# Main loop of a perceiver kernel: the copy of the values out of their PSUM bank moves from VectorE to ScalarE

## The diff under test

ScalarE copies the values to `Vt` after the minimum has been signalled and before the exponential of the same tile, after it has waited as VectorE does for the weighted sums that read the same `Vt` buffer. VectorE no longer copies them.

```diff
@@ -1154,6 +1154,9 @@
             def exp_keys1(b, t):
                 n = tile_rows(t)
                 act.wait_ge(s["km_ready"], 1 + CT * b + t + 1)
+                act.wait_ge(s["pvg_done"], 1 + CT * b + max(t - 1, 0))
+                nc.scalar.copy(Vt[t % 2][0:n], vkbank[t % 2][0:n, 0:D])
+                act.wait_ge(s["km_ready"], 1 + CT * b + t + 1)
                 nc.scalar.activation(ek[t % 2][0:n], ek[t % 2][0:n], ACT.Exp).then_inc(s["e_ready"], 1)
 
             queries_high(0)
@@ -1482,7 +1485,6 @@
                 dve.wait_ge(s["vk_filled"], 1 + CT * b + t + 1)
                 dve.wait_ge(s["pvg_done"], 1 + CT * b + max(t - 1, 0))
                 nc.vector.tensor_scalar(ek[t % 2][0:n], vkbank[t % 2][0:n, D:2 * D], 0.0, None, ALU.min).then_inc(s["km_ready"], 1)
-                nc.vector.tensor_copy(Vt[t % 2][0:n], vkbank[t % 2][0:n, 0:D])
                 dve.wait_ge(s["e_ready"], 1 + CT * b + t + 1)
                 dve.wait_ge(s["accfk_done"], 1 + SUMS * b + (0 if t < 2 else max(t - 2, 1)))
 
```

## The computation

```python
# L0_xattn: 16 heads of 16
Q = query @ Wq.T + bq;  K = key_value @ Wk.T + bk;  V = key_value @ Wv.T + bv
attn = softmax(einsum('bhsd,bhtd->bhst', Q, K) / 4)
out0 = einsum('bhst,bhtd->bhsd', attn, V)        # then @ Wo.T + bo
# L1_xattn
k, v = split(kv @ Wkv.T)
k = where(k > 0, k + 1.0, exp(k))                # feature map
kv_summary = einsum('bhsd,bhse->bhde', k, v);  k_sum = k.sum(axis=-2)
```

## Where the time went without the edit

| | |
|---|---|
| median of 3 runs | 2255.43 us |
| lowest, highest | 2248.79, 2259.99 us |
| profiled execution: its time, its span | 2251.41 us, 2249.7 us |
| TensorE matmul busy (PE) | 1908.2 us, 85% |
| VectorE busy (DVE) | 1331.0 us, 59% |
| ScalarE busy (ACT) | 782.1 us, 35% |
| GpSimd busy (POOL) | 805.3 us, 36% |
| shares of the chain that ended last | PE 68%, DVE 12%, issue 9%, POOL 5%, ACT 3%, DMA 2% |
| granted TensorE clock, mean | 0.913 of full speed |

### Its profile

One profiled execution on the slowest core, in us unless ns is written; L12 is line 12 of the kernel. 1 busy time (PEld: TensorE's weight loads), 2 busy tenths in 40 slices (PEclk: granted clock), 3 DMA queues, 4 the chain that ended last, 5 costly groups with the idle time before them and its releaser, 6 DMA issues.

```text
span 2249.7 us, 37488 instructions
## 1 busy us (share of the span) xinstructions
PE 1908.2 (85%) x12790; PEld 1411.6 (63%) x12790; DVE 1331.0 (59%) x2515; ACT 782.1 (35%) x1411; POOL 805.3 (36%) x574
## 2 busy tenths in 40 slices
PE   5999999999999999999999998677976999950850
PEld 3777777777777777777777776435445666630740
DVE  5676766677677677677677676585146555560013
ACT  3445445445444444444444443021101222200210
POOL 3445445444454444553544543160010000026026
PEclk9999999999999999999999998888987999975875
DMA  6011111101011011011011001100020000032844
GB/s 232 20 41 38 38 40 40 47 30 58 29 38 50 29 48 40 29 48 40 29 48 40 29 11 42 45 1 1 0 94 1 1 1 1 1 106 74 255 149 105
DMA packets 51387, 110.54 MB, mean 49 GB/s; under 512 B 9463, under 2 KB 24412, under 8 KB 50702
## 3 DMA queue, kind: packets, MB, share of 16 engines
q1 hardware_dynamic: 42382, 95.38, 13.0%
q0 software_dynamic: 4608, 10.37, 1.8%
q10 hardware_dynamic: 4352, 4.20, 0.6%
HBM read 96.42 MB, written 15.73 MB: 50 GB/s over the span
## 4 chain that ended last, share of the span: by engine, by line
PE 68%; DVE 12%; issue 9%; POOL 5%; ACT 3%; DMA 2%; DVEq 0%; ACTq 0%; POOLq 0%; SPq 0%
PE psum L678 8%; PE psum L654 7%; PE psum L558 6%; PE psum L559 5%; PE psum L560 5%; PE psum L519 5%; PE psum L672 4%; PE psum L602 4%; PE psum L649 4%; PE psum L999 2%; DVE arena L1427 2%; PE psum L1063 2%; PE psum L865 2%; POOL gx_slots L2012 2%; DVE keys_parts L1466 2%
## 5 line engine op out<-in xcount | busy, mean ns | idle before, releaser
L1982 POOL TENSOR_TENSOR arena<-arena 128x1024 f32<-128x1024 f32 x144 | 348.1, 2417 | 167.9 <-ACT arena L1170 167.4
L1427 DVE TENSOR_REDUCE arena<-psum 128x1 f32<-128x512 f32 x400 | 270.1, 686 | 152.5 <-PE psum L602 146.4
L654 PE MATMUL psum<-q_hi,keys_parts 128*128 128x256 f32 (+1 forms) x832 | 291.7, 374 | 0.0
L1170 ACT ACTIVATE arena<-psum 128x512 f32<-128x512 f32 (+1 forms) x416 | 240.4, 595 | 127.4 <-PE psum L654 101.2
L1157 ACT ACTIVATE arena<-arena 128x256 f32<-128x256 f32 (+1 forms) x209 | 87.3, 418 | 523.9 <-DVE arena L1484 523.9
L678 PE MATMUL psum<-arena 128*128 128x256 f32 (+1 forms) x832 | 235.2, 405 | 0.0
L654 PE MATMUL psum<-q_lo,keys_parts 128*128 128x256 f32 (+1 forms) x832 | 213.6, 279 | 0.0
L602 PE MATMUL psum<-keys_parts,q_max 128*128 128x512 f32 (+1 forms) x528 | 198.3, 406 | 2.9 <-DVE arena L1427 2.6
L1971 POOL TENSOR_TENSOR arena<-arena 128x256 f32<-128x256 f32 (+1 forms) x176 | 129.2, 734 | 197.0 <-DVE arena L1489 194.8
L1466 DVE TENSOR_TENSOR keys_parts<-arena,keys_parts 64x512 fp32r<-64x512 f32 (+1 forms) x272 | 155.1, 570 | 67.7 <-ACT keys_parts L1120 63.7
L558 PE MATMUL psum<-w_hi,ctx_hi 128*128 128x512 f32 (+1 forms) x418 | 187.3, 448 | 3.0 <-ACT keys_parts L1120 3.0
(11 more groups left out here) (276 smaller groups left out, 3504.3 us busy)
## 6 DMA issues: line engine op xcount, KB each, us to landing
arena<-in_ctxT SPq DMA_DIRECT2D x48, 512.0 KB, 4.4
arena<-in_ctx SPq DMA_DIRECT2D x48, 512.0 KB, 3.6
arena<-in_w_gu SPq DMA_DIRECT2D x16, 768.0 KB, 8.4
arena<-in_w_dn SPq DMA_DIRECT2D x16, 384.0 KB, 7.1
gx_slots<-zeros SPq DMA_DIRECT2D x1, 4096.0 KB
arena<-gx_slots SPq DMA_DIRECT2D x16, 256.0 KB, 5.3
eo_slots<-arena ACTq DMA_DIRECT2D x16, 256.0 KB, 7.3
arena<-in_w_q SPq DMA_DIRECT2D x1, 2048.0 KB, 8.0
```

The source lines that it names most:

```text
L654: mm = nc.tensor.matmul(sbank[0:n, c, g * 4 * S:(g + 1) * 4 * S], keys_parts[:, 2 * c + g, t * P:t * P + n], part[:, 2 * c + g].rearrange( ...
L1170: nc.scalar.activation(PT[t % 2][0:n, c], sbank[0:n, c], ACT.Exp).then_inc(s["exp_done"], 1)
L1427: ins = nc.vector.tensor_reduce(maxq[:, u:u + 1, q], bank[:, 0:n], AX, ALU.max)
L1982: nc.gpsimd.tensor_tensor(accP[0:n], accP[0:n], PT[t % 2][0:n], ALU.add).then_inc(s["acc_done"], 1)
```

## Forecast, written ahead of the run

TensorE bounds most tiles but at a few places per batch waits for minimum, exponential, `fk`; 4 x 0.33 x 16 = 21 us gives 2276 us, less 2 us slack 2274 us, 0.8% slower, range 2258 to 2290 us.

## Measured

The kernel now needs 1.2% more time.

The changed kernel takes 2286.49 us (median of 4 runs, 2273.03 to 2294.05), the kernel before 2257.71 us beside it (4 runs, 2248.79 to 2266.56). The ratio is 1.0124, 95% interval 1.0092 to 1.0156: slower by 1.2%. The profiled execution took 2273.03 us, its span is 2270.9 us, 21.2 us more than the span before.

What follows compares the result with a forecast made beforehand.

Steps and rivals of the forecast that it cites:

- VectorE's copy had cost nothing: Main loop, VectorE: the copy runs beside the exponential, VectorE still idles 0.24 us, so removing it brings `fk` no nearer.
- The size of the moved copy: On ScalarE before the exponential: the copy holds ScalarE 0.33 us, making minimum to `fk` about 1.33 us in all tiles.
- The number of places: Four per batch can't absorb the copy: two next-key projections waiting for `fk`, two context high parts directly behind the exponential.
- The sum: Main loop: 4 x 0.33 x 16 = 21 us added, or 2276 us if nothing is absorbed.
- The 2 us taken off for slack between the places: Between some of the four places VectorE has a little slack; 2 us off 2276 us gives 2274 us.
- the counter-case: Main loop: maxima absorb the late high part, the clock rises from 0.913; time near 2260 us; chance within 0.5% 0.20.

## Looking back

### Why the prediction was right, and where its terms were off

**The main cause.** The copy, moved in front of ScalarE's exponential, makes the way from VectorE's minimum (of the keys with 0) through that exponential to VectorE's `fk` 0.27 to 0.39 us longer in every tile (0.27 us in most), and at five places of each batch this isn't absorbed, or not wholly. That makes 1.48 us a batch on average, and the main loop grew from 1322.9 to 1345.4 us. With ScalarE copying only at the tiles of those five places the loop took 1345.8 us; with ScalarE copying only at the seven other tiles, 1322.9 us; with two copies in front of each exponential, 1365.4 us. Stretches in which TensorE's clock is low, told below, take part in the averages of two of the places. The measured time rose from 2257.71 to 2286.49 us, a ratio of 1.0124 (1.0092 to 1.0156).

**That VectorE's copy had cost nothing: right.** The prediction read from the timeline that VectorE made the copy beside ScalarE's exponential and still idled 0.24 us for it. With the copy removed and none put in its place the loop took 1323.0 us, 0.1 us more than before. In the changed kernel VectorE has 70 us less work and idles 179.9 us in front of `fk`, where it had idled 48.8 us.

**The size of the moved copy: too high.** The prediction took 0.33 us, from the start of the exponential to the start of the next operation. The copy measures 0.27 us on that scale, with a length of 0.373 us against the exponential's 0.418 us. The exponential reads SBUF, the copy reads PSUM; no run separates that from the kind of operation. The Trainium skill, "ScalarE: Activation LUTs", section "What ACT_TABLE_LOAD costs", says that back-to-back ACTIVATEs overlap by about 93 ns; an estimate by it is 0.373 - 0.093 = 0.28 us, and the trace agrees (0.27). Two of the 13 tiles, 0 and 10, are outside this: there the exponential follows 0.39 us behind the start of the copy, with no overlap.

**The number of places: four forecast, five found.** Of the four, each was right. Twice a batch TensorE waits for `fk` of tile 5 and tile 9, since the projected keys of the next batch go to the bank that `fk` frees: over 15 batches these 30 waits grew from 26.8 to 35.1 us, 0.28 us each. Twice the high part of the context follows the exponentials of tiles 8 and 12 on ScalarE; VectorE's low part waits for it, then its maxima, and the batch got 0.28 and, on average, 0.31 us longer there. The same pair of operations stands at tile 4 too, where the batch got no longer; the prediction rightly counted only those on the chain of waits.

The fifth, missed, is the start of a batch. There VectorE works almost without a pause for a stretch: minimum and `fk` of tile 0, the reciprocal and the end of the last batch's output, two maxima, minimum and `fk` of tile 1. Two copies lie on it. Two batches show it in which TensorE's clock was back at 2.4 GHz before the minimum of tile 0. In the kernel before (VectorE, then TensorE; L1484 is the minimum, L1489 `fk`, L1543 the reciprocal, L602 scores for the maxima, L558 and L559 the first two matmuls of the next projection):

```profile
814.10 0.42 DVE L1484 TENSOR_SCALAR arena<-psum 128x256 f32<-128x256 f32 x1 [1.00 <-PE psum L560]
815.10 0.42 DVE L1489 SCALAR_TENSOR_TENSOR arena<-psum,arena 128x256 f32<-128x256 f32 x1 [0.25 <-ACT arena L1157]
815.44 1.74 DVE L1543 RECIPROCAL arena<-arena 128x256 f32<-128x256 f32 x1
...
820.92 0.42 DVE L1489 SCALAR_TENSOR_TENSOR arena<-psum,arena 128x256 f32<-128x256 f32 x1 [0.25 <-ACT arena L1157]
...
821.40 0.58 PE L602 MATMUL psum<-keys_parts,q_max 128*128 128x512 f32 x1
821.82 0.40 PE L558 MATMUL psum<-w_hi,ctx_hi 128*128 128x512 f32 x1
822.05 0.39 PE L559 MATMUL psum<-w_lo,ctx_hi 128*128 128x512 f32 x1
```

and in the changed kernel (L1487 is the minimum, L1491 `fk`, L1545 the reciprocal):

```profile
742.80 0.42 DVE L1487 TENSOR_SCALAR arena<-psum 128x256 f32<-128x256 f32 x1 [0.89 <-PE psum L560]
744.19 0.42 DVE L1491 SCALAR_TENSOR_TENSOR arena<-psum,arena 128x256 f32<-128x256 f32 x1 [0.97 <-ACT arena L1160]
744.53 1.74 DVE L1545 RECIPROCAL arena<-arena 128x256 f32<-128x256 f32 x1
...
750.28 0.43 DVE L1491 SCALAR_TENSOR_TENSOR arena<-psum,arena 128x256 f32<-128x256 f32 x1 [0.85 <-ACT arena L1160]
...
750.08 0.58 PE L602 MATMUL psum<-keys_parts,q_max 128*128 128x512 f32 x1
750.76 0.51 PE L558 MATMUL psum<-w_hi,ctx_hi 128*128 128x512 f32 x1
751.11 0.39 PE L559 MATMUL psum<-w_lo,ctx_hi 128*128 128x512 f32 x1
```

From the minimum of tile 0 to `fk` of tile 1 it is 6.82 us before and 7.48 us after, 0.66 us more: 0.39 us by the copy of tile 0 and 0.27 us by that of tile 1. TensorE starts L602 at the same time behind the minimum, 7.30 us before and 7.28 us after. Before, `fk` was 0.48 us ahead of it and held nothing up; after, `fk` comes 0.20 us behind its start, and from its second matmul on the projection is late by 0.36 us (7.95 and 8.31 us behind the minimum). So some 0.3 us of the 0.66 us was absorbed and the rest reached TensorE: the start took 13.65 us in the one batch and 14.00 us in the other. The prediction counted the places where TensorE waited already, and nothing waited here before the change; only slack says what a longer path will hit.

**What the clock had to do with it.** Around each change of batch TensorE's granted clock is at 1.2 GHz for some microseconds in both kernels, at other points in other batches: 98 us of the loop before, 112 us after. Where it came back about 2 us behind the minimum of tile 0, TensorE was late anyway, and the start took 14.70 to 14.74 us before and 14.56 to 14.64 us after, no more. By where the low-clock stretch lies, the batches fall into four kinds in the kernel before (in every fourth batch it is half as long) and into three kinds in the changed kernel. Tile 12 and the next start together grew by 0.50, 0.44 and 0.19 us in the three kinds that both kernels have, 0.38 us in their mean; in the mean over all kinds they grew by 0.57 us. My estimate from this is that some 0.2 us of the 1.48 us a batch, or 3 us of the loop, came with the clock; no run settles it. The 0.84 us of tiles 5, 8 and 9 lie outside these stretches.

**The sum: 21 us forecast, 22.5 us in the loop.** Four times 0.33 us is 1.32 us a batch, five times about 0.29 us is 1.48. That the sums agree is luck: a copy taken too dear, a place left out and the clock, which the sum didn't have, offset each other. The 2 us taken off for slack between the places had no ground: each of the four lost a whole copy on average. The forecast of 2274 us was 18.6 us above the time before; the medians rose by 28.8 us, and the measured 2286.49 us lies near the upper end of the range of 2258 to 2290 us.

**The absorbers of the counter-case: absent.** The prediction's way to no slowdown was that the maxima absorb the later high part and that the granted clock rises. Tile 8 paid 0.28 us in every batch and tile 12 0.31 us on average. The clock didn't rise: the mean granted clock of the main loop rounds to 0.96 in both kernels, and the time at 1.2 GHz rose from 98 to 112 us.

**Loop and time.** The loop's 22.5 us are 1.0% of the time, within the interval of the ratio, whose middle is 1.24%. What lies outside the loop took 925.5 to 937.5 us in the traces of six kernels that differ only in the loop, apart from what is zeroed once, with mean clocks over the whole span of 0.913 and 0.910 at the short end and 0.906 at the long one. So the 6 us between the loop's growth and the medians' difference aren't put down to the change.

**Why the copy was put in front of the exponential.** Minimum, copy and `fk` all read one PSUM bank, and in the changed kernel they read it in turn. The Trainium skill, "PSUM — Partial Sum Buffer", section "PSUM bank collisions raise a hardware error", says that two engines must not access one bank within the same 32 partitions at once, even to read, and that semaphores have to keep them apart. A copy behind the exponential would meet VectorE's `fk` there; that was not tried, and no run here shows a collision. On VectorE the three reads are in turn by the program order, and the copy fits into the time in which VectorE waits for the exponential.

### What to carry to other kernels

Work that an engine does while it waits for another's answer can be free, as it was here; given to the engine that is computing that answer, it becomes part of the wait, however idle that engine is on average. Price it by the start-to-start time of the operation, in each place where it will stand, and count the places where the longer path meets no slack: those that wait today, and those where today's slack is smaller than the growth, such as a stretch with two of the moved operations in a row. An average over stages can hide that the clock moved with the change, so compare stages at a like clock. Where executions vary more than the effect, compare the time between two marks around the changed part.

### What the runs showed of the hardware

ScalarE's copy of 128 x 256 values from PSUM took 0.373 us and its exponential of the same size from SBUF 0.418 us, with 0.27 and 0.32 us from start to start; in two of 13 tiles the operation behind the copy started 0.39 us after it. Around each change of batch the granted TensorE clock was at 1.2 GHz for some microseconds, 98 us of the loop before and 112 us after. Seven copies per batch more on ScalarE and as many less on VectorE left the main loop as long as it was, 1322.9 us, and the loop repeated within 0.1 us across three kernels, while the rest of the execution varied by 12 us across six.
